# Audio-tower kernel: expert logits in two products, block transposes on VectorE around the routing, and new step orders

**Profiler page.** How to read it: one execution, slowest core, us unless ns; L and a number is a source line. 1 busy time by engine, 2 the same in 40 slices (tenths; PEclk the granted TensorE clock), 3 DMA queues, 4 the chain that set the end, 5 groups by cost and what they waited for, 6 DMA issues and landing times.

```text
span 637.5 us, 17017 instructions
## 1 busy us (share of the span) xinstructions
PE 606.4 (95%) x6275; PEld 529.2 (83%) x6275; DVE 441.2 (69%) x1322; ACT 402.4 (63%) x1346; POOL 368.5 (58%) x545
## 2 busy tenths in 40 slices
PE   8886889999999999999999999999999999999796
PEld 7775779898889888898889889888888889887674
DVE  5453666768777776868777776867777786867553
ACT  3466557676866667676866667675866667666400
POOL 2566437565674847565674847566683856546300
PEclk9988969999999999999999999999999999999999
DMA  6000030120303030120303021030313020020303
GB/s 231 1 27 4 22 97 25 38 97 2 110 26 108 26 105 29 32 103 1 110 26 108 25 100 35 25 111 1 109 27 108 26 81 28 15 97 2 109 2 119
DMA packets 15460, 37.43 MB, mean 59 GB/s; under 512 B 1809, under 2 KB 4241, under 8 KB 15377
## 3 DMA queue, kind: packets, MB, share of 16 engines
q1 hardware_dynamic: 15376, 36.34, 17.1%
HBM read 33.13 MB, written 3.20 MB: 57 GB/s over the span
## 4 chain that ended last, share of the span: by engine, by line
PE 75%; ACT 7%; DVE 7%; POOL 5%; issue 3%; DMA 1%; SPq 0%; ACTq 0%; POOLq 0%; DVEq 0%
PE ps_fill L414 13%; PE ps_fill L416 11%; PE ps_fill L415 11%; PE ps_mix L642 9%; PE ps_dots L630 9%; PE ps_av L650 7%; PE ps_fill L778 6%; PE ps_fill L570 4%; ACT ex L803 3%; DVE aT L1086 3%; POOL sum L1227 2%; PE ps_fill L770 2%; ACT sq L811 2%; POOL sum L1230 1%; PE ps_fill L761 1%
## 5 line engine op out<-in xcount | busy, mean ns | idle before, releaser
L803 ACT ACTIVATE ex<-ps_dots,negmax 128x92 f32<-128x92 f32 x384 | 123.7, 341 | 7.0 <-DVE negmax L1070 6.5
L1227 POOL TENSOR_TENSOR sum<-sq 92x384 f32<-92x384 f32 x64 | 64.2, 1003 | 80.3 <-ACT sq L811 79.5
L1221 POOL TENSOR_TENSOR probs<-ex,rinv 128x552 f32<-128x552 f32 x64 | 71.0, 1109 | 29.7 <-DVE rinv L1076 29.7
L642 PE MATMUL ps_mix<-mixk,probs 64*92 64x64 f32 x1536 | 79.2, 251 | 5.5 <-DVE aT L1086 5.4
L642 PEld LDWEIGHTS ps_mix<-mixk,probs 64*92 64x92 f32 x1536 | 70.7, 163 | 16.3 <-issue 10.7
L1167 DVE SCALAR_TENSOR_TENSOR act<-ps_fill,b_neg,spread 128x368 f32<-128x368 f32 x123 | 67.9, 591 | 19.9 <-PE ps_fill L416 15.1
L803 ACT ACTIVATION_READ_ACCUMULATOR ex<-ps_dots,negmax 128x1 f32 x384 | 81.4, 212 | 0.0
L630 PE MATMUL ps_dots<-xT,yT 128*64 128x92 f32 x1536 | 75.6, 249 | 5.5 <-ACT ex L803 4.9
L630 PEld LDWEIGHTS ps_dots<-xT,yT 128*64 128x64 f32 x1536 | 65.0, 139 | 11.6 <-ACT ex L803 8.8
L1086 DVE TENSOR_TENSOR aT<-ps_mix,arstd 92x384 f32<-92x384 f32 x128 | 64.9, 547 | 7.1 <-ACT arstd L821 5.2
L1244 POOL TENSOR_TENSOR xT<-xT_split_hi,xT_split_lo 128x368 f32<-128x368 f32 x16 | 15.6, 973 | 86.1 <-DVE xT_split_lo L1146 86.1
(11 more groups left out here) (190 smaller groups left out, 1566.9 us busy)
## 6 DMA issues: line engine op xcount, KB each, us to landing
spread<-weights SPq DMA_DIRECT2D x64, 368.0 KB, 5.6
xin<-in_x SPq DMA_DIRECT2D x16, 372.0 KB, 3.2
out<-fT SPq DMA_DIRECT2D x16, 184.0 KB, 1.9
act<-w_raw SPq DMA_DIRECT2D x1, 576.0 KB, 6.5
w_sb<-w_raw SPq DMA_DIRECT2D x1, 576.0 KB, 7.2
qkv<-qk_raw SPq DMA_DIRECT2D x1, 512.0 KB, 5.2
spread<-tok_raw SPq DMA_DIRECT2D x1, 256.0 KB, 3.4
spread<-wv_raw SPq DMA_DIRECT2D x1, 256.0 KB, 5.4
```

Source lines behind the costliest of these rows:

```text
L642: last = pe.matmul(ps_mix[0:N, half, DH * c:DH * c + DH], probs[rows, (s - 1) % 2, c, :], mixk[rows, :, :].rearrange("p g i -> p (g i)"), ...
L803: last = act.activation(ex[:, s % 2, c, :], ps_dots[:, c // HALF, o:o + N], ACT.Exp, bias=negmax[:, c:c + 1], accum_out=sums[:, s % 2, c:c ...
L1221: pool.tensor_tensor(probs[:, s % 2, :, :], ex[:, s % 2, :, :], rinv[:, s % 2, :].unsqueeze(2).broadcast_to([128, CHUNKS, N]), ALU.mult).t ...
L1227: pool.tensor_tensor(sum4[:, :, :, :], sq[:, :, 0:4, :], sq[:, :, 4:8, :], ALU.add)\
```

**Starting point.**

| what | before |
|---|---|
| median of the runs | 638.5 us |
| the profiled execution's own time | 639.33 us |
| its span | 637.5 us |
| TensorE (PE) busy | 606.4 us, 95% |
| VectorE (DVE) busy | 441.2 us, 69% |
| ScalarE (ACT) busy | 402.4 us, 63% |
| GpSimd (POOL) busy | 368.5 us, 58% |
| chain that ended last | PE 75%, ACT 7%, DVE 7%, POOL 5%, issue 3%, DMA 1% |
| 0 to 88 us: PE busy | 70.6 of 88 us |
| 88 to 500 us: PE busy, DVE busy | 410.0 and 306.3 of 412 us |
| 500 to 560 us: PE busy | 59.9 of 60 us |
| 560 to 637.5 us: PE busy | 66.1 of 77.5 us |
| PE waits of 88 to 560 us, by the view of waits | 2.1 us in all |
| one group's period (from one RT to the next) | 403.39 to 439.71, 36.3 us |
| last group: RT on PE, first DVE read of the logits, last DVE routing instruction, CT on PE, end of the copy to flat | 614.16, 615.00, ends 619.11, 620.64, 621.64 |
| last group: PE on YF's products of the group before | 614.82 to 620.6 |

**Task.**

```python
h = tok(x)                                   # 64 x 92 tokens of 128 features
h = h + attention(layernorm(h))              # 8 heads, softmax, heads mixed by reattn_w, layernorm over heads
xf = layernorm(h)
scores = softmax(xf @ gate_w.T)              # 8 experts
topk_w, topk_i = top_k(scores, 2)            # the first of equal scores wins
topk_w = topk_w / (topk_w.sum(-1) + 1e-20)
combine = zeros(T, 8).at[arange(T), topk_i].add(topk_w)
h1 = relu(einsum('th,ehf->tef', xf, w1) + b1)
y = einsum('te,teh->th', combine, einsum('tef,efh->teh', h1, w2) + b2)
out = h + y + relu(xf @ sw1 + sb1) @ sw2 + sb2
```

**Change tried.** RT becomes two products of 384 columns, the gate halves as stationary side, with the logits in rows 96 to 111. VectorE turns 32 x 32 blocks: tokens then lie on 32 partitions, 12 blocks of 8 experts each (96 elements for 24). A second such transposition replaces CT's three TensorE transposes; it writes the rows that go to DRAM. CT is now one ScalarE copy, and a new step CB is one VectorE instruction. Three small tiles of the routing lie in rows 96 to 127 of a PSUM bank of the mixing product. All four kinds of order lists and the assignment of PSUM banks are changed too.

```diff
-N_ROUTE = 18
+N_ROUTE = 19
+SIDE = 32
+LOW = 96
+BLOCKS = WP // SIDE
+ROWS_CT = slice(LOW, LOW + COPIES * E)
+SIDE_ROWS = slice(LOW, LOW + SIDE)
...
+STEPS = [('dots', 0), ('mix', 0), ('max', 0), ('sq', 0), 'Z0', 'Z1', 'Z3', ('exa', 0), ('exb', 0), 'Z5', ('av', 0),
+ ('inv', 0), ('ev', 0), ('rstd', 0), ('dots', 1), 'XE', ('scale', 0), 'Z7', 'XO', 'Z6', ('av', 1), ('ev', 1),
+ ('mix', 1), ('max', 1), 'OP', ('sq', 1), 'shift', ('exa', 1), ('exb', 1), ('inv', 1), 'Z8', 'Z2', ('rstd', 1), 'TH2',
+ 'TK', ('scale', 1), 'NH2', 'Z4', ('dots', 2), 'H0', ('max', 2), 'TX2', 'TH', ('mix', 2), ('exa', 2), 'RT',
+ ('exb', 2), 'V2', ('av', 2), 'NH', ('dots', 3), ('sq', 2), 'H1', 'R2', 'V3', 'TX', ('inv', 2), ('rstd', 2), 'R3',
+ 'YF', 'Y4', ('scale', 2), ('ev', 2), 'Y6', 'Y0', 'Y2', 'XS', 'hold', ('mix', 3), ('sq', 3), ('max', 3), ('exa', 3),
+ ('exb', 3), 'Y1', 'Y3', 'Y7', 'Y5', ('inv', 3), ('rstd', 3), ('scale', 3), ('av', 3), 'CT', 'BS', ('ev', 3), 'CB',
+ 'V0']
...
-        gate_both = sb("gate_both", [128, 2 * E], F32R)
+        gate_both = sb("gate_both", [128, 128], F32R)
...
+        turned = ps_mix[SIDE_ROWS, 1, :]
+        hot1 = turned[:, 0:width].rearrange("p (k e) -> p k e", e=E)
+        top = turned[:, width:2 * width].rearrange("p (n k) -> p n k", k=BLOCKS)
+        rank = turned[:, 2 * width:2 * width + E]
...
                 elif step == "RT":
-                    for t in range(TILES):
-                        x_hi, x_lo = [m[:, R * t:R * t + R] for m in x2T]
-                        o = 2 * E * t
-                        pe.matmul(ps[:, o:o + 2 * E], x_hi, gate_both[:, :], start=True, stop=False)
-                        last = pe.matmul(ps[:, o:o + E], x_lo, gateT[0], start=False, stop=True)
-                    last.then_inc(done, 1)
-                elif step == "CT":
-                    transposes(step, G, [(ps[:, R * t:R * t + R], combine[:, t, :], ident) for t in range(TILES)])
+                    hi, lo = [m[:, :] for m in x2T]
+                    pe.matmul(ps[:, 0:WP], gate_both[:, :], hi, start=True, stop=False)
+                    pe.matmul(ps[:, 0:WP], gate_both[:, :], lo, start=False, stop=True).then_inc(done, 1)
...
+                if step == "CT":
+                    act.wait_ge(weights_flat, g + 1)
+                    at_least(act, combine_ready, g)
+                    act.activation(flat_high[:, :], flat[ROWS_CT, 0:W], ACT.Copy).then_inc(combine_high, 1)
...
-                    act.activation(flat[:, :], ps[0:E, 0:W], ACT.Copy).then_inc(weights_flat, 1)
-                    act.activation(combT[0:ROWS_CT, :], ps[0:ROWS_CT, 0:W], ACT.Copy).then_inc(high_ready[2], 1)
...
                 if step == "RT":
                     wait_filled(dve, "RT", G)
-                    sums = bank("RT")[:, 0:2 * TILES * E].rearrange("p (t r e) -> p t e r", t=TILES, r=2)
-                    dve.tensor_reduce(logit[:, :, :], sums, AX_X, ALU.add).then_inc(emptied[BANK["RT"]], 1)
+                    dve.transpose(logits[:, :, :].rearrange("p k e -> p (k e)"), bank("RT")[SIDE_ROWS, 0:WP])\
+                       .then_inc(emptied[BANK["RT"]], 1)
                     wait_emptied(dve, "RT", G)
+                    halves_of = logits[:, :, 0:2 * E].rearrange("p k (r e) -> p k e r", r=2)
+                    link(dve.tensor_reduce(logit[:, :, :], halves_of, AX_X, ALU.add))
...
                     link(dve.tensor_tensor(
-                        rows, key1[:, :, :].unsqueeze(2).broadcast_to([R, TILES, COPIES, E]),
-                        top[:, 7, :].unsqueeze(2).unsqueeze(3).broadcast_to([R, TILES, COPIES, E]), ALU.mult))
+                        chosen[:, :, 0:COPIES * E].rearrange("p k (r e) -> p k r e", e=E),
+                        key1[:, :, :].unsqueeze(2).broadcast_to([SIDE, BLOCKS, COPIES, E]),
+                        top[:, 7, :].unsqueeze(2).unsqueeze(3).broadcast_to([SIDE, BLOCKS, COPIES, E]), ALU.mult))
+                    at_least(dve, combine_high, g)
+                    at_least(dve, weights_stored, 16 * g)
+                    dve.transpose(flat[SIDE_ROWS, :], chosen[:, :, :].rearrange("p k e -> p (k e)")).then_inc(weights_flat, 1)
...
+                if step == "CB":
+                    g = G + LAG[step]
+                    dve.wait_ge(combine_high, g + 1)
+                    dve.scalar_tensor_tensor(out=combT[ROWS_CT, 0:W], in0=flat_high[:, :].bitcast(F32),
+                                             scalar=lows[:, 2:3], in1=flat[ROWS_CT, 0:W], op0=ALU.mult,
+                                             op1=ALU.add).then_inc(combine_ready, 1)
...
-                elif step == "CT":
-                    dve.wait_ge(high_ready[2], g + 1)
-                    low = combT[COPY:COPY + E, :]
-                    dve.tensor_tensor(low, ps[COPY:COPY + E, 0:W], low.bitcast(F32), ALU.subtract)\
-                       .then_inc(emptied[BANK[step]], 1)
```

More of the change, by code:

```diff
@@ L31 @@
 LN_EPS = 1e-5
-N_ROUTE = 18
-ROUTED = {"RT": 2, "R2": 12, "R3": N_ROUTE}
+N_ROUTE = 19
+ROUTED = {"RT": 3, "R2": 13, "R3": N_ROUTE}
+SIDE = 32
+LOW = 96
 COPY = 32
@@ L47, in table_columns @@
     widths = [("ident", 128), ("vecT", 12), ("gate", E), ("ln_g", HEADS), ("ln_b", HEADS // 2), ("diag16", IR),
-              ("mixw", HEADS), ("b2", 128), ("rev", TILES * E)]
+              ("mixw", HEADS), ("b2", 128), ("rev", E), ("lows", 3)]
     starts, first = {}, 0
@@ L57 @@
 EARLY = TABLE["diag16"][0]
-ROWS_CT = (COPIES - 1) * COPY + E
+ROWS_CT = slice(LOW, LOW + COPIES * E)
+SIDE_ROWS = slice(LOW, LOW + SIDE)
 BEHIND = {"dots": 0, "max": 0, "exa": 0, "exb": 0, "inv": 0, "mix": 1, "sq": 1, "rstd": 1, "scale": 1,
           "av": 2, "ev": 2}
-STEPS = [('dots', 0), ('max', 0), ('av', 0), ('ev', 0), ('mix', 0), ('exa', 0), 'Z5', 'Z3', 'Z2', ('sq', 0), ('exb', 0), 'Z6',
- ('inv', 0), 'XE', ('dots', 1), ('rstd', 0), ('max', 1), ('scale', 0), 'Z8', 'Z0', 'Z1', ('exa', 1), ('mix', 1),
[5 rows of a table removed]
+STEPS = [('dots', 0), ('mix', 0), ('max', 0), ('sq', 0), 'Z0', 'Z1', 'Z3', ('exa', 0), ('exb', 0), 'Z5', ('av', 0),
+ ('inv', 0), ('ev', 0), ('rstd', 0), ('dots', 1), 'XE', ('scale', 0), 'Z7', 'XO', 'Z6', ('av', 1), ('ev', 1),
+ ('mix', 1), ('max', 1), 'OP', ('sq', 1), 'shift', ('exa', 1), ('exb', 1), ('inv', 1), 'Z8', 'Z2', ('rstd', 1), 'TH2',
[5 rows of a table added]
 LAG = {"XE": 1, "XO": 1, "TK": 1, "TH": 1, "NH": 1, "TX": 1, "BS": 1, "V0": 1, "V2": 0, "V3": 0,
-       "OP": -1, "TH2": -1, "NH2": -1, "TX2": -1, "RT": -1, "R2": -1, "R3": -1, "CT": -1, "hold": -1, "YF": -2,
+       "OP": -1, "TH2": -1, "NH2": -1, "TX2": -1, "RT": -1, "R2": -1, "R3": -1, "CT": -1, "CB": -1, "hold": -1, "YF": -2,
        "shift": 0}
@@ L90 @@
 LAG["XS"] = 1
-NO_FILL = ("XE", "XO", "shift", "hold", "NH", "NH2", "R2", "R3", "XS", "H0", "H1", "H2", "H3", "H4")
+NO_FILL = ("XE", "XO", "shift", "hold", "NH", "NH2", "R2", "R3", "CT", "CB", "XS", "H0", "H1", "H2", "H3", "H4")
 FILLS = [step for step in STEPS if isinstance(step, str) and step not in NO_FILL]
@@ L98 @@
 NBANK = 3
-BANKS = [['Z5', 'Z6', 'Z1', 'TK', 'TH', 'V3', 'TX', 'Y5', 'Y1', 'Y0'],
- ['Z3', 'Z8', 'Z7', 'TH2', 'TX2', 'RT', 'CT', 'Y3', 'Y4', 'V0'],
- ['Z2', 'Z0', 'OP', 'Z4', 'V2', 'YF', 'Y6', 'Y2', 'Y7', 'BS']]
+BANKS = [['Z3', 'Z7', 'OP', 'TH2', 'TH', 'TX', 'Y4', 'Y2', 'Y3', 'BS'],
+ ['Z1', 'Z8', 'TK', 'TX2', 'RT', 'YF', 'Y0', 'Y1', 'Y5'],
+ ['Z0', 'Z5', 'Z6', 'Z2', 'Z4', 'V2', 'V3', 'Y6', 'Y7', 'V0']]
 BANK = {step: n for n, steps in enumerate(BANKS) for step in steps}
@@ L130, in present @@
     return exists(G + LAG[step], NG)
[L134 to L146, removed]
[4 rows of a table removed]
+ORDER_0 = [('dots', 0), ('max', 0), 'shift', 'XE', 'XO', ('exa', 0), ('exb', 0), 'prepF', ('inv', 0), 'TK', 'V3', ('dots', 1),
+ ('max', 1), ('mix', 1), 'TH', 'prepG', ('exa', 1), ('sq', 1), ('exb', 1), ('inv', 1), 'V2', ('dots', 2), ('max', 2),
+ ('rstd', 1), ('scale', 1), ('exa', 2), 'NH', ('mix', 2), ('exb', 2), ('dots', 3), ('max', 3), ('sq', 2), ('inv', 2),
+ 'TX', ('exa', 3), ('av', 2), ('rstd', 2), 'Y2', ('scale', 2), ('exb', 3), 'Y6', 'Y5', 'XS', 'Y3', ('mix', 3), 'Y1',
+ ('sq', 3), ('ev', 2), 'Y4', 'Y7', 'Y0', ('av', 3), ('rstd', 3), ('inv', 3), 'BS', 'V0', ('scale', 3), ('ev', 3)]
+ORDERS_END = [[('dots', 0), ('mix', 0), ('sq', 0), ('max', 0), ('exa', 0), 'Z3', 'Z1', 'Z4', ('exb', 0), ('inv', 0), ('av', 0),
[3 rows of a table added]
+  ('rstd', 2), 'R3', 'shift', 'V3', ('exb', 2), ('inv', 2), 'YF', ('scale', 2), ('dots', 3), 'V2', ('max', 3),
+  ('mix', 3), ('ev', 2), ('sq', 3), ('exa', 3), ('exb', 3), ('rstd', 3), ('av', 3), 'CT', ('inv', 3), ('scale', 3),
[4 rows of a table added]
 def order(G):
@@ L175, in last_expert @@
     return [step for step in order(G) if step in EXPERTS][-1]
[L178 to L181, removed]
+SETUP = ['XE', 'XO', 'prepT', 'prepW', 'TK', 'TH', 'prepO', 'prepB', 'NH', 'pA0', 'pA1', 'TX', 'pM', 'Y6', 'Y3', 'Y0', 'Y7',
+ 'Y4', 'Y5', 'XS', 'Y2', 'V0', 'Y1', 'BS', 'pD', 'prepX', 'prepE']
 def nth(step, steps):
@@ L256, in audio_tower @@
         lnb = column("ln_b")
```

(100 more changed lines are left out.)

**Outcome.** Run time stayed within half a per cent, down by 0.36%.

The changed kernel takes 636.4 us (median of 8 runs, 635.48 to 638.75) against 638.97 us of the kernel before on the same chip: ratio 0.9964, 95% interval 0.9947 to 0.9981. It is faster by 0.36%, clear of the interval but a quarter of what was forecast (628.0, range 623.5 to 634.5); the time lies outside the range.

A forecast was written before the change was run, and what follows sets the result against it. TensorE was taken to bound the kernel from 88 to 560 us. Saving 0.82 us a group in 14 groups (11.5 us), less 1 us for waits, gave 638.5 - 11.5 + 1 = 628 us, range 623.5 to 634.5.

The forecast's parts named there:

- The step that TensorE waits only 2.1 us in 472, so that every slot taken from it shortens the group: TensorE, 88 to 560 us: busy practically throughout, waits 2.1 us; every slot taken from it shortens a group's 36.3 us.
- The step that the new orders bring neither gain nor loss, with 1 us in all for more waits: TensorE-bound stretch: new orders cost nothing; VectorE delaying the emptying of banks adds 1 us of TensorE waits in all.
- The step that VectorE pays 2.6 us a group and isn't the bound: VectorE, 88 to 560 us: about 2.6 us more a group, busy share from 74% to some 82%, not the bound.
- The danger that the prediction had priced at 1 us a group: Rival: denser VectorE work makes TensorE wait about 1 us a group for banks or scaled mixing, 641 us; slower 0.07.
- The step that RT and CT save 0.40 and 0.42 us: TensorE, each group: RT's shorter products save 0.40 us, CT's removed transposes 0.42 us; 0.82 us together.
- The step that the start stays: Start of the kernel: its time stays within 0.3 us.
- The step that the end stays within 0.3 us: Last group: longer VectorE chain, but CT's wait goes; weights reach flat at about 621.8 for 621.64, end within 0.3 us.

**Why the prediction was wrong.**

**The main cause.** The new routing does take 0.72 us a group of work from TensorE, and nothing of that reaches the end: in the new orders the same remaining products take 0.77 us a group more, and a steady group (from one start of YF to the next) takes 36.02 us, 35.97 before. The 0.36% that the kernel gained come from its first iteration: with the old order of that iteration alone put back it took 638.9 us, ratio to the kernel before 0.9996.

**The step that TensorE waits only 2.1 us in 472, so that every slot taken from it shortens the group.** This step failed. TensorE was as full after the change (408.8 of 412 us busy, 410.0 before), but it was not alone on the path. With the new routing in the old orders and VectorE's work cut by nine instructions, TensorE had 0.72 us less to do, and a group still took 36.06 us. RT's saving ended in a wait for ScalarE to empty the bank of YF (0.85 us from the first logits product to YF, 0.75 before): in the kernel before YF had started 0.05 us behind that moment, so there was nothing to gain in front of it. CT's saving ended in a wait of the mixing for the scaled attention of VectorE (0.76 us from the transposes ahead of it, TX, to the mixing, 0.75 before). In the kernel before that operand was ready 0.52 us ahead of the mixing, where 0.14 was enough with the new routing; the new routing, which stands in front of it on VectorE, was still 0.45 us longer from RT's start on and made it late.

**The step that the new orders bring neither gain nor loss, with 1 us in all for more waits.** This is the mis-sized term: it is 0.77 us a group, over 10 us in all. Two things are in it: 13 changes between wide and attention products in a group for 8 (about 0.1 us each), and 0.56 us of short waits for 0.23. It isn't VectorE's load there: with nine routing instructions fewer in the changed kernel a group still took 35.98 us. And with the old routing in the new orders the two longer of these waits were there too. How much the orders cost without any other effect is not measured: that kernel, at 37.67 us a group, had a new wait of 0.74 us besides. The Trainium skill, TensorEngine Tiling (Array Packing), Key Properties, says that a change of the tiling mode drains TensorE. The 0.1 us at each change agrees with that, but a first wide product behind 128 x 128 transposes is also late by 0.08 us, so the runs don't show that the drain is all of it.

**The step that VectorE pays 2.6 us a group and isn't the bound.** The size was right: its busy time from 88 to 500 us rose from 306.3 to 335.2 us, 2.5 us a group. What it does was taken too lightly. VectorE goes through its steps in the order of the list, and in the old orders the scaled attention stands behind the whole routing. There the new routing with all its instructions made TensorE wait 2.2 us a group; its granted clock then fell from 1.00 to 0.50, its levels of 2.4 and 1.2 GHz, and the kernel took 707.6 us, 40.95 us a group. The danger that the prediction had priced at 1 us a group was real and five times as large in the old orders; the new orders avert it. So what they cost is the price of the routing, not a separate loss.

**The step that RT and CT save 0.40 and 0.42 us.** CT's 0.42 us went as forecast. RT takes 0.45 us and not 0.35, as its first product follows a mixing and is 0.28 us ahead of the second for 0.17: 0.30 us saved for 0.40. And 0.09 of the 0.75 us that RT held before were already YF's wait for its bank.

**The step that the start stays.** It fell by 3.8 us (first YF at 112.6 us for 116.4), and this is the whole gain, of which 2.6 us are left at the end. In the first 88 us TensorE isn't full (70.6 us busy before, 73.3 after), and its granted clock is 0.88 on average (0.90 after); from 88 to 112 us it is 0.95 and 1.00. As an estimate from these four, the half clock takes some 12 us of full speed from the kernel before until 112 us and 9 from the changed one, so up to 3 of the 3.8 us in these two executions can be time at half clock. What is left of the gain at an equal mean clock over the whole execution is 1 to 2 us. With the old order of the first iteration put back the first YF came at 115.2 us, so that order takes 2.6 us of the 3.8. It isn't enough by itself, for in the kernel before it cost 0.5%; which of the new banks, steps and routing it needs is not shown.

**The step that the end stays within 0.3 us.** In the last group the weights reach flat as forecast, 7.70 us after RT's start for 7.48. But behind that the end is later: from the last RT to the end of the span 24.4 us pass for 23.4. Of this 1.0 us the issue of the weights' transfer holds 0.7. The transfer of the weights is issued 1.05 us after flat is ready (618.18 to 619.23) and not 0.32 (621.64 to 621.96), because it stands behind the store of the output, and VectorE forms that output (fT, 618.22 to 618.82) only after the longer routing. The kernel before, then the one after:

```profile
621.58 0.34 SPq L556 DMA_DIRECT2D out<-fT  x1
621.96 0.33 SPq L549 DMA_DIRECT2D weights<-flat  x1
```

```profile
618.84 0.34 SPq L573 DMA_DIRECT2D out<-fT  x1
619.23 0.33 SPq L566 DMA_DIRECT2D weights<-flat  x1
```

**What to carry to other kernels.**

An engine that is 99% busy may still be one of several chains of nearly equal length: before a removed instruction is counted as gain, look at what the instruction behind it needs, when that comes ready, and whether the change itself makes it later. Work moved to another engine's list of steps is paid where it stands, not by its share of busy time, so the order has to be made anew with it and the two be judged together. Compare start-to-start distances by kind of work as well: 0.8 us a group lay in gaps of about 0.1 us that neither busy times nor the view of waits show.

**What the runs showed of the hardware.**

- With the old routing in the new orders a VectorE instruction with two SBUF inputs of 24 elements took 1.75 us instead of 0.18 while a GpSimd instruction of 1.74 us ran, and ended 0.04 us after it. In the changed kernel the routing instructions of the same step have one operand in PSUM and take 0.26 us beside the same GpSimd work:

```profile
438.43 0.26 DVE L1062 TENSOR_TENSOR hot<-key,ps_mix 32x96 f32<-32x96 f32 x1
438.73 0.28 DVE L1063 TENSOR_TENSOR ps_mix<-ps_mix,hot 32x96 f32<-32x96 f32 x1
```

```profile
438.21 1.74 POOL L507 TENSOR_TENSOR act_split_lo<-act,act_split_hi 128x736 fp32r<-128x736 f32 x1
```

  The Trainium skill, SBUF — State Buffer, section SBUF: two separate sides, states this as an exclusive lock that a VectorE instruction with two SBUF inputs and a GpSimd instruction that reads SBUF hold against each other; both traces agree. So the marks in the mixing bank do more than save space. That the tiles lie on 32 partitions for 128 is not the reason: in the new routing under the old orders CB, on 24 partitions with two SBUF inputs, took 1.41 us beside GpSimd work in the steady groups, and 0.60 us in the changed kernel, where in 15 of 16 groups none ran beside it.
- A 32 x 384 float32 transposition on VectorE takes 0.57 us from SBUF and 0.59 us from PSUM, as long as its other work on so many columns.
- A wait of TensorE of 2.2 us in each group was followed by a granted clock of 0.50 for the next 6 us (368 to 374 us). In the kernels before and after, whose waits there are up to 0.4 us, and in the new orders with the old routing, where some are 1.0 us, it was 1.00 from 88 to 500 us.
